# Rounding the bias tiles of a windowed attention inside its stream of turning units, with longer fills of TensorE in a second attention's rotation

**Profile.** How to read it: one execution, slowest core, us unless ns; L and a number is a source line. 1 busy time by engine, 2 the same in 40 slices (tenths; PEclk the granted TensorE clock), 3 DMA queues, 4 the chain that set the end, 5 groups by cost and what they waited for, 6 DMA issues and landing times.

```text
span 735.8 us, 11774 instructions
## 1 busy us (share of the span) xinstructions
PE 634.3 (86%) x4262; PEld 494.6 (67%) x4262; DVE 437.7 (59%) x1110; ACT 302.1 (41%) x660; POOL 180.8 (25%) x228
## 2 busy tenths in 40 slices
PE   2999999998998899999999999898899954789980
PEld 2587776685874686768786867786487643778870
DVE  3177768856537674548774145635776489466652
ACT  4556533015534374357542212542475290233330
POOL 4330005214322200121005113342200117255531
PEclk9999999999999999999999999899999976999995
DMA  8522020100000000030000006300000040011114
GB/s 221 135 79 76 2 71 1 35 10 0 1 2 0 1 1 1 22 112 28 1 2 1 17 27 227 127 2 1 1 0 2 2 143 21 22 49 55 53 41 139
DMA packets 23032, 31.86 MB, mean 43 GB/s; under 512 B 4036, under 2 KB 18613, under 8 KB 22976
## 3 DMA queue, kind: packets, MB, share of 16 engines
q1 hardware_dynamic: 20320, 26.42, 11.7%
q0 software_dynamic: 2656, 4.69, 2.3%
HBM read 23.78 MB, written 7.32 MB: 42 GB/s over the span
## 4 chain that ended last, share of the span: by engine, by line
PE 64%; DVE 16%; issue 8%; ACT 5%; DMA 3%; POOL 3%; SPq 1%; POOLq 0%; ACTq 0%; DVEq 0%
PE ps L745 17%; PE ps L725 7%; PE ps L1263 5%; PE ps L1070 3%; PE ps L919 3%; PE ps L720 2%; POOL rstd L582 2%; PE ps L1208 2%; PE ps L775 2%; PE ps L1191 2%; PE ps L864 1%; DVE yn L1633 1%; PE ps L1283 1%; PE ps L1121 1%; PE ps L951 1%
## 5 line engine op out<-in xcount | busy, mean ns | idle before, releaser
L725 PE MATMUL ps<-ident_r 128*128 128x512 f32 x450 | 153.6, 450 | 19.4 <-issue 12.9
L1696 DVE TENSOR_REDUCE neg_max<-ps 98x2 fp32r<-98x392 f32 (+3 forms) x168 | 96.1, 577 | 46.8 <-PE ps L1121 17.1
L582 POOL TENSOR_TENSOR rstd<-veps,half_neg 128x1 f32<-128x1 f32 x57 | 31.0, 551 | 327.2 <-DVE veps L1638 327.2
L725 PEld LDWEIGHTS ps<-ident_r 128*128 128x128 f32 x450 | 83.5, 203 | 37.7 <-issue 15.1
L1340 ACT ACTIVATE shared_work<-ps 128x512 f32<-128x512 f32 (+2 forms) x144 | 75.8, 531 | 75.8 <-PE ps L919 51.4
L745 PE MATMUL ps<-w_l_wqkv,yT 96*128 96x192 f32 (+3 forms) x208 | 52.2, 407 | 0.7 <-DVE yT L1672 0.7
L1263 PE MATMUL ps<-w_high,yP 128*128 x138 | 37.7, 355 | 11.1 <-issue 6.5
L745 PEld LDWEIGHTS ps<-w_l_wqkv,yT 96*128 96x128 f32 (+1 forms) x208 | 35.6, 182 | 16.2 <-issue 4.5
L919 PE MATMUL ps<-minus_r,neg_max 128*128 128x256 f32 (+1 forms) x216 | 44.4, 278 | 0.0
L1318 ACT COPY yT<-ps 96x512 f32<-96x512 f32 (+2 forms) x14 | 7.1, 523 | 75.4 <-PE ps L739 61.5
L739 PE MATMUL ps<-ident,yn 128*96 128x128 f32 (+1 forms) x88 | 17.2, 288 | 21.3 <-DVE yn L1633 17.0
(11 more groups left out here) (321 smaller groups left out, 1470.8 us busy)
## 6 DMA issues: line engine op xcount, KB each, us to landing
e_lows<-in_e_gu SPq DMA_DIRECT2D x8, 768.0 KB, 7.2
e_lows<-in_e_down SPq DMA_DIRECT2D x8, 288.0 KB, 7.3
rel_scratch<-shared_rows SPq DMA_DIRECT2D x8, 248.1 KB
y_back<-result_rows SPq DMA_DIRECT2D x4, 384.0 KB, 4.6
x_in<-in_x SPq DMA_DIRECT2D x3, 480.0 KB, 3.1
w_l_wqkv<-in_l_wqkv SPq DMA_DIRECT2D x3, 432.0 KB
w_l_w<-in_l_w SPq DMA_DIRECT2D x2, 576.0 KB, 5.7
shared_k_tok<-in_f_w SPq DMA_DIRECT2D x2, 576.0 KB, 4.8
```

Source lines behind the costliest of these rows:

```text
L582: nc.gpsimd.tensor_tensor(rstd[:, t:t + 1], veps[:, t:t + 1], half_neg[:, t:t + 1], ALU.pow).then_inc(L["rstd"].sem, 1)
L725: mm(ps[:, bank, :], ident_r[:], ident_r[:].unsqueeze(1).to_broadcast([128, 4, 128]), start=True, stop=True)
L1696: last = v.tensor_reduce(neg_max[r, i, 0:n], ps[r, S_BANKS[i % 2], c0:c0 + n * w].rearrange("p (n w) -> p n w", w=w), AX.X, ALU.min)
```

**Starting point.**

- median of three runs: 734.59 us (732.83 to 735.16)
- profiled execution, its time / its span: 737.58 us / 735.8 us
- granted TensorE clock, mean: 0.962 of full
- TensorE busy: 634.3 us (86%)
- VectorE busy: 437.7 us (59%)
- ScalarE busy: 302.1 us (41%)
- POOL busy: 180.8 us (25%)
- chain that ended last: PE 64%, DVE 16%, issue 8%, ACT 5%, DMA 3%, POOL 3%
- filling products, L725: 450, together 153.6 us

**Reference program.**

```python
# block 0: windows of 14 x 14 tokens, 12 heads of 16
attn = einsum('bqc,bkc->bqk', q * scale, k)
rel_h = einsum('bhwc,hkc->bhwk', r_q, Rh)
rel_w = einsum('bhwc,wkc->bhwk', r_q, Rw)
attn = attn + rel_h[..., None] + rel_w[..., None, :]
attn = softmax(attn); out = attn @ v
# block 1: a Fourier mixer
# block 2: attention in blocks of 64 tokens
q, k = rms(q), rms(k)
q = q * cos + _rotate(q) * sin
k = k * cos + _rotate(k) * sin
att = softmax(where(mask, q @ k.T * scale, -max)); y = att @ v
# then two feed-forward layers and a third attention
```

**Modification.** The five bias tiles are rounded within the stream: ScalarE rounds tiles 2, 4 and 1 after its units 4, 7 and 11, VectorE tiles 3 and 0 ahead of its units 5 and 9. POOL forms all five low parts, in the order 2, 3, 4, 0, 1, ahead of its additions for the projection. The slots of tiles 0 and 1 lie in the region of the key slots. TensorE waits for the low parts ahead of unit 16, with two and three filling products; it runs ten products instead of seven ahead of unit 0. In the rotation the fills ahead of the three waits are 3, 9 and 8 products instead of 3 each.

```diff
--- before.py
+++ after.py
@@ -226,7 +226,7 @@
 
         def bias_slots(t):
             if t < 4:
-                return k_tok[:, t].rearrange("p h (d e) c -> p h d (e c)", d=2)
+                return (k_slots if t < 2 else k_tok)[:, t].rearrange("p h (d e) c -> p h d (e c)", d=2)
             return place("rows", TILES * BIAS * HEADS, [128, HEADS, 2, BIAS], F32R)
 
 
@@ -358,7 +358,7 @@
         rest_in = [sem(f"rest_in{it}") for it in range(PAIRS)]
         nat_out, nat_in = signal("nat_out", 1), signal("nat_in", 1)
         sl_mm, sl_hi, sl_ev = signal("sl_mm", 24), signal("sl_hi", 24), signal("sl_ev", 24)
-        b_high, b_low = signal("b_high", TILES), signal("b_low", TILES)
+        b_high, b_high_v, b_low = signal("b_high", 3), signal("b_high_v", 2), signal("b_low", TILES)
         prep_act, prep_sel = sem("prep_act"), sem("prep_sel")
         xb_ready, xmb_ready = signal("xb_ready", TILES), signal("xmb_ready", TILES)
         mlp_mm, m1_ev = signal("mlp_mm", 6 + TILES), signal("m1_ev", 12)
@@ -601,6 +601,13 @@
                 skew_rest(pool, rest_in[it], 64)
                 nc.gpsimd.tensor_tensor(relsel[:, :, 2 * WIN:BIAS, :], q_windows, q_windows, ALU.mult
                                         ).then_inc(rel_mask.sem, 1)
+                for t, high in ((2, b_high.at(it, 1)), (3, b_high_v.at(it, 1)), (4, b_high.at(it, 2)),
+                                (0, b_high_v.at(it, 2)), (1, b_high.at(it, 3))):
+                    n = rows_of(t)
+                    pool.wait_ge(*high)
+                    parts = bias_slots(t)[0:n]
+                    nc.gpsimd.tensor_tensor(parts[:, :, 1], relsel[0:n, t].rearrange("p k h -> p h k"),
+                                            parts[:, :, 0].bitcast(F32), ALU.subtract).then_inc(b_low.sem, 1)
                 loaded(pool, "l0_bproj", "l0_b2")
                 pool.wait_ge(x_loaded.sem, (it + 1) * 16)
                 for t in range(TILES):
@@ -876,19 +883,15 @@
                           ).then_inc(v_mm.sem, 1)
                 qk_tile(4)
                 pe.wait_ge(*v_ev.at(it, 4))
-                keep_busy(7, 3)
+                keep_busy(10, 3)
                 pe.wait_ge(*qk_hi.at(it, 2 * TILES))
                 pe.wait_ge(*qk_lo.at(it, 4 * TILES))
-                for u in range(16):
-                    slot_unit(u)
-                    keep_busy(1, 3)
-                keep_busy(2, 3)
-                pe.wait_ge(*b_high.at(it, 1))
-                for t in range(TILES):
-                    keep_busy(3, 3)
-                    pe.wait_ge(*b_low.at(it, t + 1))
-                pe.wait_ge(*b_high.at(it, TILES))
-                for u in range(16, 24):
+                for u in range(24):
+                    if u == 16:
+                        keep_busy(2, 3)
+                        pe.wait_ge(*b_low.at(it, 4))
+                        keep_busy(3, 3)
+                        pe.wait_ge(*b_low.at(it, TILES))
                     slot_unit(u)
                     keep_busy(1, 3)
                 pe.wait_ge(*sl_hi.at(it, 24))
@@ -1097,8 +1100,8 @@
                 qkv(qkv2_mm, l2_wqkv)
                 pe.wait_ge(*sq2.at(it, 2))
                 pe.wait_ge(*ra2.at(it, 3))
-                for t in range(1, NAT):
-                    keep_busy(3, 2)
+                for t, products in zip(range(1, NAT), (3, 9, 8)):
+                    keep_busy(products, 2)
                     pe.wait_ge(*qk2_ev.at(it, 4 * t))
                 keep_busy(4, 2)
                 pe.wait_ge(*qk2_hi.at(it, 2 * NAT))
@@ -1395,18 +1398,17 @@
                 act.wait_ge(prep_sel, 4)
                 for t in range(TILES):
                     qk_high(t)
-                for u in range(16):
+                for u in range(24):
                     slot_even(u)
-
-                act.wait_ge(rel_in.sem, (it + 1) * (16 * RELDMAS))
-                act.wait_ge(rest_in[it], 16 * RESTDMAS)
-                act.wait_ge(*rel_mask.at(it, 1))
-                for t in range(TILES):
-                    n = rows_of(t)
-                    nc.scalar.copy(bias_slots(t)[0:n, :, 0], relsel[0:n, t].rearrange("p k h -> p h k")
-                                   ).then_inc(b_high.sem, 1)
-                for u in range(16, 24):
-                    slot_even(u)
+                    if u == 4:
+                        act.wait_ge(rel_in.sem, (it + 1) * (16 * RELDMAS))
+                        act.wait_ge(rest_in[it], 16 * RESTDMAS)
+                        act.wait_ge(*rel_mask.at(it, 1))
+                    if u in (4, 7, 11):
+                        t = {4: 2, 7: 4, 11: 1}[u]
+                        n = rows_of(t)
+                        nc.scalar.copy(bias_slots(t)[0:n, :, 0], relsel[0:n, t].rearrange("p k h -> p h k")
+                                       ).then_inc(b_high.sem, 1)
                 exps(it, a0, groups0, lambda u: (WROWS, 392) if u < 2 * HEADS else (128, 256))
                 evac_T(it, a0["otr"], TILES, a0["oT"])
                 table(ACT.Gelu)
@@ -1733,13 +1735,15 @@
                     values_in(t)
                 qk_low(4)
                 for u in range(24):
-                    if u == 16:
-                        for t in range(TILES):
-                            n = rows_of(t)
-                            dve.wait_ge(*b_high.at(it, t + 1))
-                            parts = bias_slots(t)[0:n]
-                            v.tensor_tensor(parts[:, :, 1], relsel[0:n, t].rearrange("p k h -> p h k"),
-                                            parts[:, :, 0].bitcast(F32), ALU.subtract).then_inc(b_low.sem, 1)
+                    if u == 5:
+                        dve.wait_ge(rel_in.sem, (it + 1) * (16 * RELDMAS))
+                        dve.wait_ge(rest_in[it], 16 * RESTDMAS)
+                        dve.wait_ge(*rel_mask.at(it, 1))
+                    if u in (5, 9):
+                        t = {5: 3, 9: 0}[u]
+                        n = rows_of(t)
+                        v.tensor_copy(bias_slots(t)[0:n, :, 0], relsel[0:n, t].rearrange("p k h -> p h k")
+                                      ).then_inc(b_high_v.sem, 1)
                     dve.wait_ge(*sl_mm.at(it, u + 1))
                     for dst, src in slot_parts(u)[1]:
                         last = v.tensor_copy(dst, src)
```

**Effect.** Run time went down by 1.0%.

The changed kernel takes 728.07 us (median of nine, 727.56 to 731.80) against 735.29 us for the kernel before beside it (nine, 732.83 to 740.88). The ratio is 0.9897, 95% interval 0.9869 to 0.9925: faster by 1.0%, about 7.6 us. The forecast was 724.5 us.

The account below looks back on a forecast made before the run. The prediction took the first attention's hole for bias tiles and the second attention's rotation at half clock to bound the kernel. Gains of 7.0 us (3.5 per pass) and 3.4 us led to 724.5 us, between 720.5 and 729.5.

Parts of the forecast that it names:

- First step: First attention, between units 15 and 16: 5.7 us hole shrinks to 1.4 us plus short wait; net 3.5 us per pass.
- Second step: First attention's stream of units: roundings moved into ScalarE's and VectorE's streams stretch it by 0.3 to 0.7 us.
- Third step: First attention, POOL's five subtractions: about 1.1 us each, in a row from about 48 us, the last ending near 54.5 us.
- The rival: First attention: POOL's subtractions take over 2.5 us each, hole stays as long, time 734 to 738 us; chance of slower 0.04.
- Fourth step: Second attention's rotation: longer fills hold TensorE's clock, gaining about 1.2 us in the first pass, 2.2 in the second, 3.4 together.

Follow-up runs that it names:

- run 18: Not a follow-up run: in the kernel before, TensorE used to run 18 filling products between units 15 and 16 of the first attention.

**Why the prediction was right in direction and 3.6 us short.**

**What made the kernel faster.** The main cause is the hole in the first attention. Between turning units 15 and 16 TensorE used to run 18 filling products while five bias tiles were rounded; that stretch, from unit 15's start to unit 16's, shrank from 5.98 to 1.72 us. From unit 0 to the first scores each pass went from 21.81 to 18.48 us, so 3.33 us per pass and 6.65 us in all, most of the 7.6 us that the ratio gives. A second trace of the kernel before has 21.82 us for the same way in its second pass, so this is no accident of one execution. With this part of the change alone the kernel took 728.96 us, 0.9888 of the kernel before beside it; with all of it 728.07 us, 0.9897. So the bias part by itself gives the whole gain, as far as these runs resolve it.

**First step, the hole: right.** The prediction said 4.1 us off the hole, 0.6 us back as the stream of units stretches, 3.5 us per pass. Measured: 4.26 us off the hole, and 1.01 us back (unit 0 to unit 14 went from 9.38 to 10.39 us), with 0.08 us won behind, 3.33 us in all. The sum came this near by luck in part: 0.16 us more off the hole and the 0.08 us made up for more than half of a stretch that was 0.41 us too long.

**Second step, the stretch of the stream: mis-sized.** The prediction took each rounding at its own length, which four banks nearly absorb. ScalarE's three did cost 0.87 to 0.90 us. VectorE's second, a copy from SBUF (the on-chip memory) to SBUF, took 2.67 us where the first took 0.49; POOL was idle beside the first and subtracted back to back beside the second. TensorE stood 0.78 us for a bank that VectorE emptied late. With both copies replaced by an operation on two operands each took 0.84 us and TensorE's hole was gone, but the subtraction of POOL beside the second rose from 1.50 to 2.52 us. VectorE's casts out of PSUM, where TensorE's results lie, stayed at 0.54 to 0.56 us meanwhile. That POOL held the copy is inferred from this: no run kept POOL idle beside the second copy. The two copies also write different regions, but the operation on two operands took 0.84 us into either. The Trainium skill, page "SBUF — State Buffer", section "Who interferes with whom", says that VectorE and GpSimd share a pair of ports which one instruction holds for its whole length, that a copy in a two-port mode needs it, and that an operation with both inputs in SBUF meets GpSimd's reads. Both runs agree that one of the two is held up. They differ on the hold of a whole instruction: with the operation on two operands, POOL's subtraction began first, at 49.31 us, and VectorE's operation still ran its usual 0.84 us inside it, from 49.93.

**Third step, POOL's pace: nearly right.** The prediction had five subtractions at an estimated 1.1 us, the last ending near 54.5 us; measured 1.2 to 1.5 us each and 54.80 us. The rival, more than 2.5 us each and a time of 734 to 738 us, did not come.

**Fourth step, 3.4 us from longer fills in the rotation of the second attention: this one failed.** The prediction read TensorE's half clock there (four fills in 2.07 us, four transposes in 1.06) as the rotation's usual state. It was the state of one execution. In a second trace of the unchanged kernel, with the same idle of 1.4 and 1.1 us ahead of the same fills, the clock stayed at 1.00, four fills took 1.20 us, four transposes 0.63, and from the inverse transform ahead of it to the first scores it took 27.00 us, against 27.01 in the changed kernel and 28.19 in the first trace. With the bias tiles moved and the short fills kept, a third trace had the full clock there too, and 26.99 us. What ends that way is ScalarE: value copies, a table load of 1.28 us, two casts. TensorE's idle was off the critical path, and only a lost clock put TensorE on it. The longer fills alone gave 734.03 us, against 734.40 for the unchanged kernel beside it; the slowest of ten went from 741.32 to 734.45 us, the fastest from 732.38 to 732.71. It is tempting to say that the fills cut the bad executions, but that isn't shown: 741.32 us is 6.9 us above the median of its ten, more than the 3.1 us (1.2 in one pass, 1.9 in the other) that the rotation cost in the trace where the clock fell in both, and with the bias tiles moved the short fills gave 726.01 to 731.35 us (six executions), the long ones 727.56 to 731.80 (nine). The forecast's shortfall, 728.07 - 724.5 = 3.6 us, is about the size of this term.

**A sign that was there.** The profiled execution of before took 737.58 us, above all three timed ones (732.83 to 735.16). A stage in which the granted clock is 0.53, in an execution that is 2.4 us above the highest of the others, should have been priced with a chance, not in full.

**What stays open.** How often the clock falls in the rotation, and where else the slowest executions lose their time, was not measured. The fills' gain in the median is not resolved: alone they gave a ratio of 0.9963, but the unchanged kernel gave 0.9976 against the same 21 executions. The ten filling products ahead of unit 0, seven before, were not tried alone. The last stage, whose waits for gathered rows differ from trace to trace, took 132.4 us in the trace of before, 131.6 in the second one and 133.1 after the change, though the change doesn't touch it; so the median's 7.2 us can't be split to the tenth.

**What to carry to other kernels.**

When producers are idle a little in each turn of a pipelined stream, work that stood as a block between two parts of the stream can be dealt out into those turns; the gain is the hole less the stretch of the stream. Before work goes to POOL, look at which VectorE instructions will run beside it: here a copy from SBUF to SBUF was held up and an operation on two SBUF operands went with a slower POOL, while casts out of PSUM went on at their pace. Price a stage's lost clock as something that happens in some executions, and ask what would end the stage at full clock: compare the profiled execution's time with the other times, and take a second trace of the same kernel before counting on it.

**What the runs showed of the hardware that was not expected.**

- A copy of 98x384 took 0.49 us with POOL idle and 2.65 to 2.67 us with POOL subtracting, in both passes of two kernels. In the first pass of the changed kernel it did not end behind the subtraction that ran when it began (until 50.86 us) but only after the next one too (until 52.03), at 52.39.
- The granted clock differs from one execution to the next in the same stage behind the same idle: 0.53 and 1.00 ahead of the second attention, behind 1.4 and 1.1 us, and 0.52 and 1.00 in the first attention's remaining hole, behind 0.76 and 0.78 us, where six fills took 2.77 us in one pass and 1.60 or 1.61 in the three others. The Trainium skill, page "TensorE: Matmul & The Clock Gate", section "What's actually happening", says that how many products run at the lower rate at a kernel's start varies from run to run of one kernel. The two traces of the unchanged kernel show such a difference in the middle of it.
